# The second bias of an expert layer: from products into PSUM to an addition in the eviction

## The diff under test

The bias products, `ones2`, `b2hl`, the rounding, the way through HBM and their semaphores go. The second bias is loaded as it is, replicated by the host to 128 rows, into `b2c` (128 x 1024 float32, 512 KB), on ScalarE's queue behind the second weights. `result` on VectorE becomes two operations: PSUM plus the expert's 128 columns of `b2c` (the same for both halves) into `OT`, and `OT` times the share, in place, behind a wait on the first. TensorE's `second` waits for the first of them (`out_read`), GpSimd's scatter for the second (`out_sb`, as before). `result` now needs the tile's expert.

```diff
-        b2hl = sb("b2hl", [128, NE * D], f32r)
+        b2c = sb("b2c", [128, NE * D])
...
-            sp.wait_ge(S["w2_loaded"], 48)
+            sp.wait_ge(S["w2_loaded"], 64)
...
-            g_.memset(b2hl[:].bitcast(f32), 0.0).then_inc(S["b2_zero"], 1)
-
-            pool.wait_ge(S["bias_lo"], 1)
-            for row in range(2):
-                g_.dma_start(bias_dram[row].rearrange("(p n) -> p n", p=128), bias2[row][:]
-                             ).then_inc(S["bias_kept"], 16)
-            pool.wait_ge(S["bias_kept"], 32)
-            pool.wait_ge(S["b2_zero"], 1)
-            g_.dma_start(b2hl[0:2, :], bias_dram).then_inc(S["bias_loaded"], 16)
...
-            act.dma_start(bias[:], b2).then_inc(S["bias_in"], 16)
...
-            for dst, src in ((w2s, w2), (tio, tiota), (tailt, tail)):
+            for dst, src in ((w2s, w2), (b2c, b2), (tio, tiota), (tailt, tail)):
...
-            v.memset(one2[:], 0.0).then_inc(S["setup_vector"], 1)
-            dve.wait_ge(S["setup_vector"], 1)
-            v.memset(one2[0:2, :], 1.0).then_inc(S["setup_vector"], 1)
-            dve.wait_ge(S["setup_vector"], 2)
-            v.tensor_copy(ones2[:], one2[:])
-
-            dve.wait_ge(S["bias_in"], 16)
-            v.tensor_copy(bias2[0][:], bias[:]).then_inc(S["bias_hi"], 1)
-            dve.wait_ge(S["bias_hi"], 1)
-            v.tensor_tensor(bias2[1][:], bias[:], bias2[0][:].bitcast(f32), ALU.subtract).then_inc(S["bias_lo"], 1)
...
-            def result(t, u):
+            def result(t, u, e):
 
                 dve.wait_ge(S["out_ps"], t + 1)
                 v.tensor_tensor(OT[:, u], PS[:, 6 + u % 2, 0:TH * D].rearrange("p (h d) -> p h d", h=TH),
-                                cd[:, u, :, 0:1].broadcast_to([128, TH, D]), ALU.mult).then_inc(S["out_sb"], 1)
-            slots(dve, TILES, [(2, split), (2, later_weights), (1, columns), (0, result)], (later_weights, columns))
+                                b2c[:, bass.ds(e * D, D)].unsqueeze(1).broadcast_to([128, TH, D]), ALU.add
+                                ).then_inc(S["out_read"], 1)
+                dve.wait_ge(S["out_read"], t + 1)
+                v.tensor_tensor(OT[:, u], OT[:, u], cd[:, u, :, 0:1].broadcast_to([128, TH, D]), ALU.mult
+                                ).then_inc(S["out_sb"], 1)
+            slots(dve, TILES, [(2, split), (2, later_weights), (1, columns), (0, result)], (later_weights, columns, result))
...
-            pe.wait_ge(S["bias_loaded"], 16)
-            pe.wait_ge(S["w2_loaded"], 48)
+            pe.wait_ge(S["w2_loaded"], 64)
...
                 if not below(t, 2):
-                    pe.wait_ge(S["out_sb"], t - 1)
+                    pe.wait_ge(S["out_read"], t - 1)
                 pe.wait_ge(S["gelu"], 2 * t + 2)
                 for h in range(TH):
                     o = PS[:, 6 + u % 2, h * D:(h + 1) * D]
                     for c in range(FC):
-                        mm(o, GT[:, u % 2, c, h * 128:(h + 1) * 128], w2s[:, bass.ds(e * FH + c * D, D)],
-                           start=(c == 0), stop=False)
-                    last = mm(o, ones2[:], b2hl[:, bass.ds(e * D, D)], start=False, stop=True)
+                        last = mm(o, GT[:, u % 2, c, h * 128:(h + 1) * 128], w2s[:, bass.ds(e * FH + c * D, D)],
+                                  start=(c == 0), stop=(c == FC - 1))
                 last.then_inc(S["out_ps"], 1)
...
-        "b2": a(L0_ffn_b2).reshape(128, -1),
+        "b2": rows(a(L0_ffn_b2).reshape(-1), 128),
```

More of the change, by code:

```diff
@@ L87, in early_fusion_kernel @@
 def early_fusion_kernel(nc, x, txt, w_tok, w_qkvr, small_in, w1, b2, w2, rope, tail, tiota,
-                        routed, results, h1_dram, bias_dram, out):
+                        routed, results, h1_dram, out):
     f32, f32r, u32, i32, bf16 = (mybir.dt.float32, mybir.dt.float32r, mybir.dt.uint32, mybir.dt.int32,
@@ L126, in early_fusion_kernel @@
         one3 = sb("one3", [R, NT])
[L127 to L131, removed]
         trb = sb("trb", [R, 2, R], bf16)
@@ L244, in early_fusion_kernel @@
         acc = PS[:, ACC, 0:N]
-        names = """tok_weights qkv_weights small_weights w1_loaded w2_loaded setup_gpsimd setup_vector vp_rest w1_hi bv_sum bv_cols bv_ps bout_sb
-            weights_rounded b1_ps b1_kept b2_zero bias_in bias_hi bias_lo bias_kept bias_loaded x0 x1 txt_loaded kept_h rest av_rest
+        names = """tok_weights qkv_weights small_weights w1_loaded w2_loaded setup_gpsimd vp_rest w1_hi bv_sum bv_cols bv_ps bout_sb
+            weights_rounded b1_ps b1_kept x0 x1 txt_loaded kept_h rest av_rest
             tok_ps xnT_ps qk_ps v_ps h0 bn1 bn2 bn3 stats1 stats2 stats3 rstd1 rstd1_steps xn xnT_sb hb rope qk_sb
@@ L252, in early_fusion_kernel @@
             share_steps routed_cols rank_ps pos pos_steps pos_read slots scat0 scat1 table_steps table_ready ends_ready
-            tails row0 row1 row2 row3 xT_ps w_sb x_hi x_lo hidden_ps gelu out_ps out_sb cols place out0
+            tails row0 row1 row2 row3 xT_ps w_sb x_hi x_lo hidden_ps gelu out_ps out_read out_sb cols place out0
             out1 out2 out3 in0 in1 in2 in3 in4 in5 in6 in7 nr3 y3 t3 rstd3 rstd3_steps carried bias_row sum_ps res_ps c3 g3 fin st0 st1 st2 st3 st4 st5 st6 st7"""
@@ L1078, in _ @@
             dve.wait_ge(S["pos_read"], B)
-            dve.wait_ge(S["w2_loaded"], 48)
+            dve.wait_ge(S["w2_loaded"], 64)
             v.tensor_copy(basu[:], base[0:1, :]).then_inc(S["ends_ready"], 1)
@@ L1540 @@
         args.append(nc.dram_tensor(f"dram_{name}", shape, f32).ap())
-    args.append(nc.dram_tensor("dram_bias", (2, NE * D), mybir.dt.float32r).ap())
     args.append(nc.dram_tensor("out_0", (B, N, D), f32, kind="ExternalOutput").ap())
```

## What the kernel has to compute

```
xn = layer_norm(x, ln_g, ln_b)
probs = softmax(einsum('bsd,de->bse', xn, Wg))
top_p, top_i = top_k(probs, 2)
conf = top_p / top_p.sum(-1, keepdims=True)
h = gelu(einsum('bsd,edh->bseh', xn, W1) + b1)        # hidden width 512
o = einsum('bseh,ehd->bsed', h, W2) + b2               # b2: 8 x 128, the second bias
sel = take_along_axis(o, top_i[..., None], axis=2)
return layer_norm(x + einsum('bskd,bsk->bsd', sel, conf), out_g, out_b)
```

## The kernel as it stood

| | us |
|---|---|
| median of 3 runs | 1436.22 |
| lowest and highest | 1434.65, 1436.59 |
| the profiled execution, its own time | 1437.18 |
| its span in the trace | 1435.3 |
| first and last second product (L1438) | 1042.6, 1314.7 |

### Its profile

One profiled execution on the slowest core, in us unless ns is written; L12 is line 12 of the kernel. 1 busy time (PEld: TensorE's weight loads), 2 busy tenths in 40 slices (PEclk: granted clock), 3 DMA queues, 4 the chain that ended last, 5 costly groups with the idle time before them and its releaser, 6 DMA issues.

```text
span 1435.3 us, 34511 instructions
## 1 busy us (share of the span) xinstructions
PE 1317.1 (92%) x8386; PEld 1099.1 (77%) x8387; DVE 894.0 (62%) x3124; ACT 1024.7 (71%) x3008; POOL 837.9 (58%) x1845
## 2 busy tenths in 40 slices
PE   5899999999999999999999999997699999997874
PEld 4777788777887777787778877776599999996331
DVE  3776666776666766667666667664355444443777
ACT  2688887888888888878888888887155555553676
POOL 2136665566665566655666655666556666665444
PEclk9999999999999999999999999999599999998987
DMA  6001111111110101110111101100222222222763
GB/s 238 19 28 32 37 51 35 31 35 31 50 38 31 35 31 34 50 35 31 35 31 50 38 31 35 31 15 28 72 70 78 77 77 77 75 73 61 198 178 95
DMA packets 69507, 82.39 MB, mean 57 GB/s; under 512 B 11650, under 2 KB 59773, under 8 KB 68946
## 3 DMA queue, kind: packets, MB, share of 16 engines
q1 hardware_dynamic: 57264, 57.17, 13.6%
q0 software_dynamic: 11328, 19.07, 4.3%
q10 hardware_dynamic: 866, 5.60, 0.9%
HBM read 52.13 MB, written 30.65 MB: 58 GB/s over the span
## 4 chain that ended last, share of the span: by engine, by line
PE 55%; DVE 18%; POOL 10%; issue 9%; ACT 5%; DMA 1%; DVEq 1%; ACTq 0%; POOLq 0%; SPq 0%
PE PS L1285 10%; PE PS L1438 10%; PE PS L1247 8%; PE PS L1201 6%; PE PS L1265 4%; DVE bst L876 4%; DVE nmax L954 3%; PE PS L1425 3%; PE PS L1427 3%; PE PS L1426 3%; PE PS L1291 2%; POOL rs L466 2%; ACT E L696 2%; DVE xn L901 2%; POOL qT L489 2%
## 5 line engine op out<-in xcount | busy, mean ns | idle before, releaser
L1247 PE MATMUL PS<-kT,qs 128*128 128x273 f32 x1024 | 281.8, 398 | 1.8 <-ACT E L696 1.4
L1285 PE MATMUL PS<-AT,VP 128*128 128x273 f32 x1024 | 279.4, 395 | 0.0
L696 ACT ACTIVATE E<-PS,nmax 128x273 f32<-128x273 f32 x512 | 243.9, 484 | 25.7 <-DVE nmax L954 21.1
L954 DVE TENSOR_REDUCE nmax<-PS 128x2 f32<-128x546 f32 (+1 forms) x288 | 206.8, 718 | 72.3 <-PE PS L1247 72.3
L585 POOL DMA_INDIRECT dram_routed<-xr,slu x192 | 189.0, 984 | 60.5 <-issue 60.5
L1247 PEld LDWEIGHTS PS<-kT,qs 128*128 128x128 f32 x1024 | 184.4, 190 | 36.2 <-issue 2.9
L641 POOL DMA_INDIRECT dram_results<-arena,du x152 | 166.0, 1092 | 62.9 <-issue 53.3
L723 ACT COPY AT<-PS 128x512 f32<-128x512 f32 x256 | 150.1, 586 | 60.7 <-PE PS L1265 60.7
L1285 PEld LDWEIGHTS PS<-AT,VP 128*128 128x128 f32 x1024 | 175.5, 191 | 20.6
L1265 PEld LDWEIGHTS PS<-small,E 128*128 128x128 f32 x1024 | 126.2, 141 | 53.1 <-ACT ATR L730 22.0
L1265 PE MATMUL PS<-small,E 128*128 128x128 f32 x1024 | 156.4, 274 | 8.9 <-ACT ATR L730 8.7
(11 more groups left out here) (191 smaller groups left out, 2790.4 us busy)
## 6 DMA issues: line engine op xcount, KB each, us to landing
arena<-in_x SPq DMA_DIRECT2D x32, 588.0 KB
arena<-dram_routed SPq DMA_DIRECT2D x76, 144.0 KB
dram_h<-H SPq DMA_DIRECT2D x32, 147.0 KB
w1hl<-dram_h SPq DMA_DIRECT2D x32, 147.0 KB
stage<-dram_results SPq DMA_DIRECT2D x16, 196.0 KB
AT<-dram_results SPq DMA_DIRECT2D x16, 196.0 KB
out<-VP SPq DMA_DIRECT2D x32, 98.0 KB
dram_routed<-xr,slu POOLq DMA_INDIRECT x192, 2.3
```

The costliest lines, as they stand in the source:

```text
L696: nc.scalar.activation(bank, PS[0:rows, 2 * ((par + u) % 2) + t, 0:N], ACT.Exp, bias=nmax[0:rows, u, t:t + 1], accum_out=esum[0:rows, u, t ...
L954: v.tensor_reduce(nmax[0:rows, u], PS[0:rows, b0:b0 + 2, 0:N], AX.X, ALU.max, negate=True).then_inc(S["max"], 1)
L1247: last = mm(PS[0:rows, 2 * ((par + u) % 2) + t, 0:N], q, kT[:, par, 0:N], start=True, stop=True)
L1285: last = mm(acc, VP[:, par, g, c, :], AT[:, g, c, :], start=(g == 0 and c == 0), stop=False)
```

## Timing with the edit

The edit saved 0.77% of the run time.

The changed kernel takes 1424.45 us (median of 6 runs, 1423.69 to 1426.83) where the kernel before took 1436.06 beside it. The ratio is 0.9923, with a 95% interval of 0.9910 to 0.9936: faster by 11 us (0.8%), within 9 to 13. That is inside the range that was given and 5 us above the time that was forecast.

What follows compares the result with a forecast made beforehand. TensorE working through its list was taken to bound the expert stage. Removed bias products (-17.2 us) plus the later last scatter (+0.46) gave -16.7, so 1419.5 us from the median of 1436.22; range 1416.5 to 1427.0.

Steps and rivals of the forecast that it cites:

- The forecast's own ends: Whole-kernel times of 1417.7 us (0.25 us a tile gained) and 1423.0 us, around the forecast of 1419.5.
- rival 2: Expert stage: GpSimd (POOL) becomes the bound, its queue full, second scatter lengthened; 3.50 us a tile, 1427.6 us; chance 0.07.
- the prediction's own signs: Expert stage: PE and PEld at 100%, 30 loads a tile, results 3.38 to 3.41 us apart, VectorE's second operation about 0.42.
- the sign of being wrong altogether: PE waiting for VectorE's weight copy or split at the loop's end, or scatters of 1.4 us in pairs.
- Rival 1: Expert stage: PE itself paces, not its loader; 0.18 us a tile goes, 13.2 us gained, 1423.0 us; chance 0.13.
- The price of two bias products: TensorE, each of 76 tiles: removing both gains 0.226 us a tile, 17.2 us, with 13.7 and 19.0 as ends.
- the mean load: TensorE's loader in the expert stage: one load takes 0.113 us on average, so two are 0.226 a tile.
- The three readings: Price of both bias products a tile: 0.25 us by loader starts, 0.226 by mean load, 0.18 by PE's starts.
- VectorE's tightest slot: Loop's end, result to weight copy: copy ends at 3.03 us against a deadline of 3.33, leaving 0.30; cost none.
- The tail: Behind the last tile, GpSimd's scatter starts later by VectorE's second operation: +0.46 us once.
- rivals 2, 3 and 4: GpSimd (POOL) paces: 3, no gain, 1436.7 us, chance 0.05; 4, held up at its scatters, slower, 1451.9 us, 0.05.
- The start: Ahead of the stages: rounding, DMAs and a clear go, 512 KB more are loaded; 0 us, within 0.5 either way.

Runs made afterwards that it cites:

- TensorE's part alone: The changed kernel with the second bias left out and VectorE's result in one operation as before: 1420.65 us, ratio 0.9902 to the kernel before.

## Looking back

### Why the prediction was right and where it was off

*The time: inside the range, and in part by luck.* The forecast's own ends were 1417.7 and 1423.0, and 1424.45 lies outside them. The range reached further for the sake of rival 2, and what rival 2 describes didn't happen. By the prediction's own signs it is no clean hit either: PEld is at 99% and not at 100, the tiles take 3.43 us and not 3.38 to 3.41, and what it named as the sign of being wrong altogether, TensorE waiting for the weight copy at the loop's end, is there in one tile of four, at a price of 2.7 us. The 30 loads a tile, the second operation of 0.42 and the load of expert numbers near 1.0 are as it said.

*What bounds the stage: right.* TensorE's list set the stage before and sets three of four tiles after. Rival 1, TensorE's own steps as the pace, gave nearly the right time (1423.0) for the wrong reason: with the columns split the loads still came at 0.112.

*The price of two bias products: too high.* The step that failed is the mean load, 2 x 0.113 = 0.226 a tile or 17.2 us. Measured: 0.194, 14.7 us. The mean took every load as equal. The second bias product had its own load of 0.11 and shortened the two steps behind it by 0.03; without it these take that much longer, and it frees 0.080 only. The three readings disagreed most there (0.14, 0.113 and 0.054 for it), and that could have been the hint: the last of them saw that the neighbour changes.

*VectorE's tightest slot: wrong, and the largest miss in kind.* The text had found the right slot and left 0.30 us in it; it is 0.17 short. Four entries were small. From result to copy it takes 2.46 us (1179.87 to 1182.33) in place of 2.34. The load isn't the cause of that: at the turn of the loop three numbers already took 0.85 in the trace (0.75 is the median of both places), so four at 1.03 are 0.18 more, less than the 0.25 allowed. But the register instructions around it, for which the text had no entry, grew too: from the loop's branch to the load from 0.29 to 0.40, from the load's end to the split from 0.05 to 0.13. The copy took 0.72, not 0.69. The result starts 0.10 later behind its product. And the handing over from the copy's end (1183.05) to the hidden products' load (1183.28), 0.23 us, was left out altogether. Together 0.48, less 0.03 because the tile shrank less than thought: that turns 0.30 into -0.15, against the 0.17 measured. The stated price, "one slot in four would pay it", was the right form: 16 tiles, 2.7 us in place of the 2 named for a cover gone by 0.1, and of the 0 in the sum.

*The tail: right in size, by another path.* Behind the last but one result, VectorE and GpSimd in the kernel before:

```profile
1313.06 0.43 DVE L1146 TENSOR_TENSOR arena<-PS,cd 128x256 f32<-128x256 f32 x1 [2.23 <-issue]
...
1313.62 0.19 POOL L459 TENSOR_TENSOR holdp<-epsT 98x1 f32<-98x1 f32 x1 [0.47 <-issue]
...
1318.28 0.97 POOL L641 DMA_INDIRECT dram_results<-arena,du  x1 [0.30 <-issue]
```

and in the changed kernel:

```profile
1301.15 0.42 DVE L1121 TENSOR_TENSOR arena<-PS,b2c 128x256 f32<-128x256 f32 x1 [1.54 <-PE PS L1416]
...
1302.17 0.19 POOL L445 TENSOR_TENSOR holdp<-epsT 98x1 f32<-98x1 f32 x1 [0.24 <-issue]
...
1305.16 0.21 POOL L445 TENSOR_TENSOR holdp<-epsT 98x1 f32<-98x1 f32 x1
...
1306.83 0.97 POOL L627 DMA_INDIRECT dram_results<-arena,du  x1 [0.30 <-issue]
```

From the result's first operation to the copy 0.56 became 1.02 us: the +0.46 of the sum, to which 0.10 of the register instruction come. GpSimd then takes 5.63 us to the end of its last scatter in both. So the last tile's second operation isn't the one that is paid: GpSimd comes to that tile's copy straight from the scatters ahead of it (1305.16, no idle time), and the 0.46 comes by way of the last tile but one.

*GpSimd as the bound (rivals 2, 3 and 4): no.* The mean scatter fell from 1.09 to 1.03 us, the copies still wait for VectorE, and with TensorE's part alone the tiles went down to 3.433 at once. The contention with VectorE operations of two SBUF inputs that "GPSIMD Engine Reference" in the Trainium skill (Specifications) states has no visible price here: the second operation is such a one in every tile.

*The start: within its bound, but not told apart.* The stage began 0.2 us earlier; among the kernels of this study that start varies by 3.

The sum by measured terms: -14.7 + 2.7 + 0.5 = -11.5 us; the spans differ by 11.0, the runs by 11 with an interval of 9 to 13. Of the 1.2 us that the span is longer behind the last second product, 0.7 lie ahead of the last scatter. The other 0.5 lie behind it, in the last stage, where the kernels of this study differ by as much as 1.2 with the same code; no cause is shown for it.

### What to carry to other kernels

When the bound engine gets faster, every chain that was in time loses that much slack: list the few tightest slots with their hand-overs (copy's end to reader's start), not the mean idle of an engine, for the mean here said that VectorE had a third of its time left. Price a removed instruction by what its neighbours will do without it; where readings of the same step disagree, look whether a neighbour is the reason. And a load of several numbers into registers is an instruction on the path, whose time here depended on where it starts; the register instructions around it count as well.

### What the runs showed that was not expected

Four consecutive numbers loaded into VectorE's registers take 0.35 us from a place that is a multiple of four and 1.03 from one two off it; three took 0.74 to 0.88, and a single one 0.30:

```profile
L309 DVEq TENSOR_LOAD <-tab x24: 296/304/425, 1036.7 to 1309.6; - x24
```

Four from the right place thus cost little more than one; from the wrong place, more than three. An operand with an offset from a register put 0.10 us between product and result. The step from one load of 128 columns to the next is 0.112 us, with 64 float32 columns behind it as with 128.

GpSimd's scatters were shorter wherever VectorE had the second operation: their mean is 1.02 to 1.04 us in the five kernels that have it and 1.07 to 1.09 in the five that don't. Why was not tested.
